# Two of ScalarE's three softmax exponentials moved behind expert work in a ViT tower kernel on one core

## The chip, the cores and the metric

The kernel runs on one core of a Trainium2 chip. The metric is the device time of one execution in microseconds (us), lower is better. Names of engines: TensorE (PE in the profile), VectorE (DVE), ScalarE (ACT), GpSimd (POOL), SyncE (SP).

## What is computed

Four blocks, each with a layer norm behind it, on 64 images of 64 tokens with 64 features (4096 tokens): a wavelet tokenizer with attention, a mixture of 8 experts, a recurrent attention over the state, and last the block that matters here, a graph attention that yields the gates of 4 experts:

```python
def _forward(x, edge_index, W_gat, att_src, att_dst, b_gat, ln_gamma, ln_beta, W1, b1, W2, b2):
    h = (x_flat @ W_gat).reshape(M, HEADS, NUM_EXPERTS)
    src = jnp.concatenate([edge_index[0], loops]); dst = jnp.concatenate([edge_index[1], loops])
    e = jax.nn.leaky_relu(a_src[src] + a_dst[dst], negative_slope=0.2)
    e_max = jax.ops.segment_max(e, dst, num_segments=M)
    ee = jnp.exp(e - e_max[dst])
    alpha = ee / (segment_sum(ee, dst)[dst] + 1e-16)
    agg = segment_sum(h[src] * alpha[:, :, None], dst) + b_gat
    scores = _layernorm(agg, ln_gamma, ln_beta).reshape(M, HEADS, NUM_EXPERTS).mean(1)
    topk_s, topk_i = jax.lax.top_k(scores, TOP_K)          # 2 of 4 experts
    w = jax.nn.softmax(topk_s, axis=-1)
    for ei in range(NUM_EXPERTS):
        g = jnp.where(topk_i == ei, w, 0.0).sum(-1)
        hh = jax.nn.gelu(x @ W1[ei] + b1[ei], approximate=False)
        out = out + g[..., None] * (hh @ W2[ei] + b2[ei])
```

The graph has 262144 edges among 16384 nodes. The kernel sees the tokens as 4096 nodes, sorts the edges by destination ahead of this block, and folds edges that lie outside into one "far" row.

## The kernel before

The program is written engine by engine: each engine has its own list of instructions in the order of the source, and semaphores tie them. There is no scheduler; what stands earlier in an engine's list runs earlier, and an instruction that waits holds all behind it on its engine.

The last stage, `graph_and_experts`, has two strands.

The *graph strand* works on a list of `PART` = 192 edges per partition, in `NCH` = 3 chunks of `CW` = 64. GpSimd gathers one row of the node table per edge and partition, one indirect DMA for each of the list's columns (L2051; 156 are asked for here). VectorE's `rows_of_chunk(j)` waits for the chunk's gathers, computes running maxima (L2324) and the exponents into the tile `E` (`edge_weight_and_decay`; last step L2337, semaphore `dif_s`), waits for ScalarE's exponential (`w_s`), multiplies (L2341) and scans (L2346, L2349) into `R` (`segment_rows`). SyncE writes each chunk of `R` to HBM (`segment_table`, L2025). Behind the third write GpSimd gathers the last row of each node (`node_rows`, L2062, 32 of them, 16 for each half of the nodes), and VectorE does for each half the merge (`merge_half`, L2357; its exponential is `rescale` on ScalarE, L2149), the gates (`gates_of`, L2371 to L2407, with ScalarE at L2154, L2156 and L2158) and the mixing of the experts.

The *expert strand* works on `NG` = 4 groups of 1024 tokens and `EXP1` = 4 experts. For each group and expert TensorE computes the first layer (`layer1`, L2079) into two banks, ScalarE applies the GELU to both (`hidden(g, e)`, L2128, into `masked_scores`). Then for four pieces i per group TensorE computes the second layer (`layer2`, L2089), ScalarE copies it out with the bias (`keep_features(i)`, L2134), TensorE turns it to tokens (`to_tokens`, L2096) and ScalarE copies that out (`keep_tokens(i)`, L2140, into `state_x`). Each step waits for the one in front, so TensorE can run ahead of ScalarE by only two or three banks. The expert outputs are needed first when the gates of the first half are ready (groups 0 and 1) and then for the second half (groups 2 and 3).

ScalarE's exponential of a chunk is

```python
def weights(k, j):
    act.wait_ge(dif_s, k * NCH + (j + 1))
    act.activation(E[:, :, :, :], E[:, :, :, :], ACT.Exp).then_inc(w_s, 1)
```

GELU, Exp and Sqrt live in different tables of ScalarE; where the function changes, a table load (ACT_TABLE_LOAD) is put in by the compiler. `last` is the last pass over the list; here it is pass 0, the only one.

## Time and profile before

| | |
|---|---|
| time, median of 3 runs | 820.31 us (819.95 to 826.86) |
| the profiled execution's own time | 826.86 us |
| its span (first to last instruction) | 824.9 us |
| busy: TensorE, VectorE, ScalarE, GpSimd | 424.0, 603.1, 268.3, 195.4 us |
| last gather of the list begins | 714.39 us |
| exponentials of the three chunks begin | 629.86, 684.42, 723.56 us |

Busy shares are of the whole span and mix stages with different limits; the stage of the change begins at about 511 us. Times in rows are counted from the first instruction of the profiled execution. "issue" is idle time for which the profile shows no releaser, "remote" one whose releaser it can't place.

### The profile page before, as it was taken

The page shows a single profiled execution, that of the slowest core. Times are in us where ns is not written, and L with a number is a line of the kernel's source. Part 1 is how long each engine was busy: PE and PEld are TensorE (multiplying, and loading weights), DVE is VectorE, ACT ScalarE, POOL GpSimd, SP SyncE. Part 2 cuts the span into 40 slices and gives each one's busy share as a digit, 9 for nine tenths or more (in the row PEclk, how much of TensorE's full clock was granted, in tenths as well). Part 3 has the DMA queues.
Part 4 walks back from the last instruction along what each step waited for, and adds up shares of the span by engine and source line. Part 5 has one row for each costly group of instructions (what it writes and reads, how often), then busy time and mean ns, then how long its engine had stood idle before and what let it go on. Part 6 is the DMA issues. An engine that isn't in the chain of part 4 may idle for free.

```text
span 824.9 us, 10421 instructions
## 1 busy us (share of the span) xinstructions
PE 424.0 (51%) x3409; PEld 306.5 (37%) x3409; DVE 603.1 (73%) x2087; ACT 268.3 (33%) x589; POOL 195.4 (24%) x202
## 2 busy tenths in 40 slices
PE   4996476585764687996965982572001000072000
PEld 4875466563663224564865942120000000031000
DVE  3999999958699899986889568699972005141387
ACT  2499587429112131214200132340001000063155
POOL 0100000000000000001000001777777777517500
PEclk9999669878567677998969596695555555577555
DMA  9200000010000000000100000111111212511002
GB/s 204 38 2 1 1 2 1 2 24 8 3 2 1 1 0 2 2 2 9 26 1 0 1 1 21 10 10 10 10 10 8 48 10 9 46 40 10 8 0 51
DMA packets 26681, 13.11 MB, mean 16 GB/s; under 512 B 21161, under 2 KB 25833, under 8 KB 26353
## 3 DMA queue, kind: packets, MB, share of 16 engines
q0 software_dynamic: 6016, 2.32, 4.4%
q1 hardware_dynamic: 17696, 9.04, 4.2%
q10 hardware_dynamic: 2904, 0.98, 0.8%
q8 instruction: 29, 0.48, 0.3%
q14 instruction: 36, 0.29, 0.1%
HBM read 8.43 MB, written 3.90 MB: 15 GB/s over the span
## 4 chain that ended last, share of the span: by engine, by line
issue 16%; DVE 14%; another core or an unknown queue 8%; PE 7%; ACT 3%; POOL 2%; DMA 1%; DVEq 0%; ACTq 0%; POOLq 0%
DVE state_x L1780 2%; POOL node_rows L2062 2%; PE bank L1602 2%; ACT masked_scores L2128 1%; DVE state_x L1777 1%; PE bank L1625 1%; PE bank L1614 1%; PE bank L2089 1%; PE bank L310 1%; PE bank L1592 1%; DVE list_raw L1446 1%; DMA list_by_scatter<-bin_slots 1%; DVE v_sums_and_norms L2433 1%; DVE list_sorted L1443 1%
## 5 line engine op out<-in xcount | busy, mean ns | idle before, releaser
L2051 POOL DMA_INDIRECT gathered<-node_table,list_src_i x156 | 156.8, 1005 | 157.1 <-issue 157.1
L437 ACT ACTIVATE dst_one_hot<-dst_lo,sign_edges 128x256 bf16<-128x256 bf16 x224 | 90.8, 511 | 16.6 <-PE bank L496 16.6
L2079 PE MATMUL bank<-h_features,e_w 64*128 64x512 f32 x64 | 27.4, 809 | 129.8 <-ACT masked_scores L2128 120.1
L496 PE MATMUL bank<-dst_one_hot 128*128 128x128 bf16 x1024 | 72.3, 244 | 39.3 <-DVE dst_one_hot L566 39.3
L496 PEld LDWEIGHTS bank<-dst_one_hot 128*128 128x128 bf16 x1024 | 71.0, 112 | 40.7 <-DVE dst_one_hot L566 40.3
L566 DVE TENSOR_SCALAR dst_one_hot<-dst_hi 128x256 bf16<-128x256 bf16 x512 | 76.1, 353 | 0.3 <-ACT edge_keys_then_tokens L421 0.3
L2079 PEld LDWEIGHTS bank<-h_features,e_w 64*128 64x128 f32 x64 | 11.5, 236 | 142.6 <-ACT masked_scores L2128 125.5
L2324 DVE TENSOR_TENSOR_SCAN edge_max_so_far<-before_penalty,edge_max_so_far,gathered 128x64 f32<-128x64 f32 x8 | 2.5, 370 | 64.9 <-DMA gathered<-node_table,list_src_i 64.9
L1080 ACT ACTIVATE z_then_h<-bank,e_B,e_A 128x512 f32<-128x512 f32 x32 | 23.0, 774 | 63.3 <-PE bank L901 63.3
L566 DVE TENSOR_SCALAR dst_one_hot<-dst_lo 128x256 bf16<-128x256 bf16 x288 | 42.6, 363 | 0.0
L2311 DVE TENSOR_REDUCE edge_dst<-v_sums_and_norms 128x192 f32<-128x6144 f32 x4 | 41.9, 10481 | 0.1
L2062 POOL DMA_INDIRECT node_rows<-segment_table,segment_end_i x32 | 30.6, 957 | 31.9 <-DMA segment_table<-segment_rows 22.4
L1206 DVE CUSTOM_DVE_ANT_0 rank_prod_then_keyed<-bank,bin_one_hot 128x128 f32<-128x128 f32 x160 | 34.5, 286 | 0.3 <-DVE slot_key L1198 0.3
L879 POOL PARTITION_ALL_REDUCE bin_max_all<-bin_max x1 | 0.3, 350 | 143.9 <-DVE bin_max L1220 143.9
L2096 PE MATMUL bank<-ident,v_sums_and_norms 128*128 128x128 f32 x64 | 12.3, 323 | 41.5 <-issue 32.0
L461 POOL PARTITION_ALL_REDUCE left_max<-left_keys x1 | 0.4, 352 | 137.2 <-DVE left_keys L587 137.2
L2145 ACT ACTIVATE edge_weight_and_decay<-edge_weight_and_decay 128x512 f32<-128x512 f32 x3 | 1.9, 629 | 92.5 <-issue 92.4
L926 PE MATMUL bank<-h_and_v_then_places,rank_prod_then_keyed 128*128 128x192 bf16 x320 | 30.0, 255 | 2.2 <-DVE rank_prod_then_keyed L1266 1.9
L926 PEld LDWEIGHTS bank<-h_and_v_then_places,rank_prod_then_keyed 128*128 128x128 bf16 x320 | 27.8, 102 | 8.5 <-DVE rank_prod_then_keyed L1266 7.3
L317 ACT COPY h_features<-bank 128x512 f32<-128x512 f32 x8 | 4.7, 586 | 74.1 <-PE bank L310 74.1
L2096 PEld LDWEIGHTS bank<-ident,v_sums_and_norms 128*128 128x128 f32 x64 | 7.9, 159 | 54.9 <-issue 37.6
L1274 DVE SCALAR_TENSOR_TENSOR res_and_probs_t_then_h2w<-bank,e_low,h_and_v_then_places 128x512 f32<-128x512 f32 x32 | 22.5, 746 | 5.4 <-PE bank L913 5.0
(453 smaller groups left out, 1097.9 us busy)
## 6 DMA issues: line engine op xcount, KB each, us to landing
gathered<-node_table,list_src_i POOLq DMA_INDIRECT x156
segment_table<-segment_rows SPq DMA_DIRECT2D x3, 768.0 KB
dst_one_hot<-in_L_ffn_edge_index SPq DMA_DIRECT2D x2, 1024.0 KB, 7.3
out_dram<-edge_keys_then_tokens SPq DMA_DIRECT2D x4, 256.0 KB, 2.9
images_then_col_weights<-in_x SPq DMA_DIRECT2D x2, 441.0 KB
images_then_col_weights<-in_x ACTq DMA_DIRECT2D x2, 441.0 KB
e_w<-in_L_ffn_W SPq DMA_DIRECT2D x6, 128.0 KB, 4.1
node_rows<-segment_table,segment_end_i POOLq DMA_INDIRECT x32
```

The lines of the kernel that those rows point to most:

```text
L437: ins = act.activation(hot[q % 2][:, :, 64 + HOTS + k, :], x, ACT.Sign, bias=edge[:, k:k + 1])
L496: ins = pe.matmul(G.bank[0][:, 0:P], hot[u][:, b, 0:64, i:i + PAIR], hot[u][:, b, 64:P, i:i + PAIR], start=False, stop=True, skip_group_ch ...
L566: ins = dve.tensor_scalar(hot[q % 2][:, :, at + v, :], x, float(v), None, ALU.is_equal)
L926: ins = pe.matmul(sent[:, k * SENT_RANKS:(k + 1) * SENT_RANKS], keyed[:, q % SEND_BUFS, k, i, :], place[:, q % SEND_BUFS, i, :], start=Fal ...
L1080: act.activation(H1[:, n % 2, u, :], G.bank[2 * (n % 2) + u][:, :], ACT.Relu, bias=w.par["B1"][:, q:q + 1], scale=w.par["A1"][:, q:q + 1]) ...
L1206: o.mark(dve.tensor_tensor_reduce(out=prod[:, t, :], in0=count, in1=hot[:, c, :], scale=1.0, scalar=0.0, op0=ALU.mult, op1=ALU.add, accum_ ...
L1274: dve.scalar_tensor_tensor(out=H2w[:, g % 2, u, q, :].rearrange("p (b f) -> p b f", f=T), in0=G.bank[4 + u][:, :].rearrange("p (b f) -> p ...
L2051: pool.indirect_dma_start(Gt[:, j, :], None, A["table"], bass.IndirectOffsetOnAxis(ap=G.src_i[:, j:j + 1], axis=0)).then_inc(gat[g // per_ ...
L2062: pool.indirect_dma_start(N[:, c, :], None, A["ends"], bass.IndirectOffsetOnAxis(ap=end_i[:, c:c + 1], axis=0)).then_inc(ends_in[c // H2], 16)
L2079: pe.matmul(G.bank[2 * (n % 2) + u][:, :], W1[r, e, :], G.hT[r, g * TILE:(g + 1) * TILE], start=True, stop=True).then_inc(l1_mm, 1)
L2096: ins = pe.transpose(G.bank[5 + i % 3][:, h * P:(h + 1) * P], G.by_feature[:, i % 3, h * P:(h + 1) * P], G.ident[:, :])
L2311: f.then(dve.tensor_reduce(AD[:, h, :], by_node.rearrange("p c n -> p n c"), AX_X, ALU.add))
```

## The change

Before, ScalarE has all three exponentials in one place of its list, in group 2 behind the first GELU pair. After, the first stays there, the second stands at the same place of group 3, and the third behind the last copy of group 3, ahead of `rescale(last, 0)`. Nothing else changes.

```diff
@@ -2192,9 +2192,8 @@
             hidden(g, 0)
             if g >= 1:
                 keep_tokens(4 * g - 1)
-            if g == NG - 2:
-                for j in range(NCH):
-                    weights(last, j)
+            if g >= 2:
+                weights(last, g - 2)
             for e in range(1, EXP1):
                 hidden(g, e)
             if g == 0:
@@ -2204,6 +2203,7 @@
                 if i > 4 * g:
                     keep_tokens(i - 1)
         keep_tokens(4 * NG - 1)
+        weights(last, NCH - 1)
         rescale(last, 0)
         gate(0)
         scaled_experts(0, 0)
```

On ScalarE, in group 2 (L2145 is the exponential, L2144 its wait with a register, L2128 the GELU), the difference of the two lists reads:

```order
 L2145 ACT_TABLE_LOAD
 L2145 ACTIVATE edge_weight_and_decay<-edge_weight_and_decay 128x512
-L2144 REGISTER_ALU
-L2145 ACTIVATE edge_weight_and_decay<-edge_weight_and_decay 128x512
-L2144 REGISTER_ALU
-L2145 ACTIVATE edge_weight_and_decay<-edge_weight_and_decay 128x512
 L2128 ACT_TABLE_LOAD
 L2128 ACTIVATE masked_scores<-bank,e_b 128x512 x6
```

The second and third exponential leave this place. Further down in the same list, at the start of group 3 (L2140 is the copy of the turned outputs):

```order
 L2128 ACTIVATE masked_scores<-bank,e_b 128x512 x2
 L2140 COPY state_x<-bank 128x4x128
+L2144 REGISTER_ALU
+L2145 ACT_TABLE_LOAD
+L2145 ACTIVATE edge_weight_and_decay<-edge_weight_and_decay 128x512
+L2128 ACT_TABLE_LOAD
 L2128 ACTIVATE masked_scores<-bank,e_b 128x512 x6
 L2134 ACTIVATE v_sums_and_norms<-bank,e_b_by_feature 128x512 x2
```

The second exponential stands here now, with a table load on either side. And at the end of the experts, ahead of the merge's exponential (L2148, L2149):

```order
 L2134 ACTIVATE v_sums_and_norms<-bank,e_b_by_feature 128x512
 L2140 COPY state_x<-bank 128x4x128 x2
+L2144 REGISTER_ALU
+L2145 ACT_TABLE_LOAD
+L2145 ACTIVATE edge_weight_and_decay<-edge_weight_and_decay 128x512
 L2148 ISA
-L2149 ACT_TABLE_LOAD
 L2149 ACTIVATE node_z<-node_z 128x2x64
```

The third exponential brings the table load that the merge's had. The lists of the other four engines are the same in both kernels.

## Rows read from the trace of the kernel before

**Rows 1.** GpSimd's gathers in order of time: start us, us, engine, line, operation.

```profile
511.30 1.29 POOL L2051 DMA_INDIRECT gathered<-node_table,list_src_i  x1 [109.89 <-issue]
...
632.92 3.53 POOL L2051 DMA_INDIRECT gathered<-node_table,list_src_i  x1 [0.30 <-issue]
...
714.39 0.94 POOL L2051 DMA_INDIRECT gathered<-node_table,list_src_i  x1 [0.30 <-issue]
737.74 0.94 POOL L2062 DMA_INDIRECT node_rows<-segment_table,segment_end_i  x1 [22.41 <-DMA segment_table<-segment_rows]
```

**Rows 2.** VectorE in order of time, last pass over the list (same columns).

```profile
630.52 1.23 DVE L2341 TENSOR_TENSOR segment_rows<-gathered,edge_weight_and_decay 128x1024 f32<-128x1024 f32 x1 [16.98 <-issue]
...
679.49 1.23 DVE L2324 TENSOR_TENSOR_SCAN edge_max_so_far<-before_penalty,edge_max_so_far,gathered 128x64 f32<-128x64 f32 x4 [43.22 <-DMA gathered<-node_table,list_src_i]
...
696.52 0.38 DVE L2349 TENSOR_TENSOR_SCAN segment_rows<-edge_weight_and_decay,segment_rows 128x64 f32<-128x64 f32 x1 [1.02 <-issue]
718.63 1.24 DVE L2324 TENSOR_TENSOR_SCAN edge_max_so_far<-before_penalty,edge_max_so_far,gathered 128x64 f32<-128x64 f32 x4 [21.73 <-DMA gathered<-node_table,list_src_i]
...
728.72 0.38 DVE L2346 TENSOR_TENSOR_SCAN segment_rows<-edge_weight_and_decay,segment_rows 128x64 f32<-128x64 f32 x1 [0.85 <-issue]
...
732.55 1.10 DVE L2349 TENSOR_TENSOR_SCAN segment_rows<-edge_weight_and_decay,segment_rows 128x64 f32<-128x64 f32 x4
758.87 0.56 DVE L2357 TENSOR_TENSOR node_rows<-node_rows,node_has_edges 128x384 f32<-128x384 f32 x1 [25.23 <-DMA node_rows<-segment_table,segment_end_i]
```

**Rows 3.** Chain that ended last: the DMA of the segment table, start us, us, what.

```profile
733.73 3.22 DMA segment_table<-segment_rows
```

**Rows 4.** ScalarE in order of time, from the first exponential on.

```profile
629.86 0.63 ACT L2145 ACTIVATE edge_weight_and_decay<-edge_weight_and_decay 128x512 f32<-128x512 f32 x1
684.42 0.63 ACT L2145 ACTIVATE edge_weight_and_decay<-edge_weight_and_decay 128x512 f32<-128x512 f32 x1 [53.93 <-issue]
723.56 0.63 ACT L2145 ACTIVATE edge_weight_and_decay<-edge_weight_and_decay 128x512 f32<-128x512 f32 x1 [38.51 <-issue]
724.21 1.28 ACT L2128 ACT_TABLE_LOAD   x1
...
739.42 3.61 ACT L2128 ACTIVATE masked_scores<-bank,e_b 128x512 f32<-128x512 f32 x6
...
756.69 1.28 ACT L2149 ACT_TABLE_LOAD   x1
761.57 0.31 ACT L2149 ACTIVATE node_z<-node_z 128x128 f32<-128x128 f32 x1 [3.59 <-issue]
```

**Rows 5.** ScalarE, table load ahead of the wait for the logits.

```profile
773.96 1.28 ACT L2158 ACT_TABLE_LOAD   x1
782.04 0.26 ACT L2158 ACTIVATE gate_exp<-gate_scores 128x64 f32<-128x64 f32 x1 [6.79 <-DVEq L2397]
```

**Rows 6.** ScalarE beside the gathers, experts of the first half.

```profile
545.69 3.61 ACT L2128 ACTIVATE masked_scores<-bank,e_b 128x512 f32<-128x512 f32 x6
557.95 0.69 ACT L2134 ACTIVATE v_sums_and_norms<-bank,e_b_by_feature 128x512 f32<-128x512 f32 x1 [8.65 <-remote]
562.86 0.69 ACT L2134 ACTIVATE v_sums_and_norms<-bank,e_b_by_feature 128x512 f32<-128x512 f32 x1 [4.22 <-PE bank L2089]
...
627.96 0.58 ACT L2140 COPY state_x<-bank 128x512 f32<-128x512 f32 x1 [8.76 <-remote]
```

**Rows 7.** TensorE, second layer of the experts just before those copies (same columns).

```profile
550.40 1.94 PE L2089 MATMUL bank<-masked_scores,e_w 128*64 128x512 f32 x8
```

**Rows 8.** VectorE, first and last step of the gates of each half.

```profile
763.68 0.34 DVE L2371 TENSOR_SCALAR node_den<-node_den 128x64 f32<-128x64 f32 x1
...
784.40 0.23 DVE L2407 TENSOR_TENSOR gates<-gate_exp,gate_s 128x64 f32<-128x64 f32 x1
...
796.03 0.20 DVE L2371 TENSOR_SCALAR node_den<-node_den 128x64 f32<-128x64 f32 x1
...
805.09 0.22 DVE L2407 TENSOR_TENSOR gates<-gate_exp,gate_s 128x64 f32<-128x64 f32 x1
```

## Prediction

> **What bounds the kernel now.** I read the page first and then, from 500 us on, the timelines of four engines and the chain of waits. VectorE has the largest share of the span, but not in this stage. The last stage hangs on GpSimd: 156 gathers, one by one, from 511.30 us to the last, which starts at 714.39 and takes 0.94 [rows 1]. That is 203.1 us for 155 steps, 1.31 us each, and nothing in the stage can shorten it but GpSimd being held up less. VectorE stands waiting for the gathers of the second chunk until 679.49 (43.22 us idle) and for those of the third until 718.63 (21.73 us idle) [rows 2]. From there the chain is short: VectorE's formulas of the third chunk, the exponential at 723.56 on ScalarE, the scans until 732.55 + 1.10 = 733.65, the write of the segment table (3.22 us), GpSimd's gathers of the node rows from 737.74 on, and the first half of them in VectorE's hands at 758.87 [rows 1 to 4]. Then the gates and the mixing of both halves, to the end.
>
> ScalarE is on this chain only through short things: the three exponentials of a chunk, one per half at the merge, and small ones in the gates. Its large work, the experts of groups 2 and 3, stands between 724.21 and 756.69 + 1.28 = 757.97 now, since the instruction stream holds it behind the third exponential [rows 4]. That lies beside the chain: the exponential of the merge starts at 761.57, with 3.59 us of idle time in front of it, released by VectorE and not by the experts.
>
> **The change part by part.** The three exponentials keep their order among themselves; the second now stands behind the rest of group 2 (and the first two GELUs and one copy of group 3), the third behind the rest of group 3. VectorE, TensorE, GpSimd and SyncE issue what they issued, in the same order. So the questions are how late ScalarE comes to the second and third exponential, what two more table loads cost, and what it is worth to have ScalarE free after the third.
>
> First, lateness. The first exponential ends at 629.86 + 0.63 = 630.49. What moves ahead of the second took from 724.21 to 739.42 before, table load included: 15.21 us. Add one load of 1.28 back to the exponential's table: ScalarE would be ready at 630.49 + 15.21 + 1.28 = 646.98. The second exponential can't start before its data, 684.42. Margin 37.4 us. What moves ahead of the third took from 739.42 to 756.69, 17.27 us; with a load at each end it is 19.83, from 684.42 + 0.63 = 685.05 to 704.88, and the third exponential's data are there at 723.56. Margin 18.7 us [rows 4]. Both moved pieces then lie in ScalarE's own idle time of 53.93 and 38.51 us; cost on the path 0. TensorE has nothing else to do in these stretches, so its part of the experts moves along with it. What waits behind ScalarE's moved work is only VectorE, at the two exponentials; the expert outputs are asked for from 784 us on, later than either order delivers them.
>
> Second, the loads. Before there are three in this part (one just ahead of the first exponential, and those at 724.21 and 756.69) [rows 4]; after there are five, one ahead of each exponential and one behind each of the first two, and none ahead of the merge's. Two more make 2.6 us. Whether a load waits with the instruction behind it is seen in the gates: the load starts at 773.96, 8.1 us before its exponential at 782.04, so it runs ahead of the wait [rows 5]. So it is hidden as long as the margins hold, cost 0; with the margins gone, 1.28 each. The Trainium skill, page "ScalarE: Activation LUTs", section "What ACT_TABLE_LOAD costs", adds a drain of about 1.4 us to each load. In this trace the load at 724.21 starts 0.02 us after the exponential in front of it ends, so no such drain is seen; with the drain, an estimate by that page, ScalarE would be ready some 3 us later at each exponential, which both margins still cover, and the sum stays.
>
> Third, ScalarE free after 724.2. The merge's exponential is released by VectorE at 761.57 in either order, so this gives 0. There is one stretch where relief could show: VectorE's scans of the third chunk have holes, one of 0.85 in front of 728.72 and two more of 0.33 and 1.02, 2.2 us in all, just when the experts restart. But the scans of the second chunk have the like, such as 1.02 in front of 696.52, with neither TensorE nor the experts at work [rows 2]. The nearer case is the second chunk, same instructions, so I take 0 and keep 2.2 us as a gain for the range. The one GpSimd delay I can tie to this stage's VectorE, a gather of 3.53 us at 632.92 while VectorE scans the first chunk [rows 1, 2], stays where it is, since the first exponential stays.
>
> Sum, against the profiled execution's own 826.86 (span 824.9 and 2.0 around it): 0 + 0 + 0. That execution is 6.55 above the median of the runs shown, 820.31; I carry the difference of zero over to the median: **820.3 us**.
>
> **Rivals.** *A, ScalarE is not back in time (slower).* The sum takes the pace of 724 to 757, but the moved work will run beside the gathers, where the trace shows quite another pace. After the six GELUs at 545.69 come eight copies out of PSUM, from 557.95 to 627.96; from the GELUs' end at 549.30 to the last copy is 78.7 us, 9.8 us each, though TensorE had delivered long before (the copy at 562.86 reads a bank that TensorE was done with at 552.34) and each copy takes 0.6 to 0.7 [rows 6, 7]. Before and after 557 the same gathers run, so I can't name what holds ScalarE. In the moved place the pace decides like this, with p for one copy: ahead of the second exponential two loads, eight GELUs and eight copies, 2.6 + 4.8 + 8p, against the 53.9 us there are (630.49 to 684.42), so p up to 5.8 costs nothing; ahead of the third 2.6 + 3.6 + 8p against 38.5 (685.05 to 723.56), so p up to **4.0**. Behind the late exponential wait VectorE's scans, the table's write and all that follows, so lateness goes to the end one for one. At p = 9.8 the second starts at 630.49 + 85.8 = 716.3 and the third at 716.9 + 84.6 = 801.5: 78 us late, 898 us. At 4.9, the best step of that stretch (557.95 to 562.86), the third is at 685.05 + 45.4 = 730.5, 6.9 late: 827. At 6, 17 late: 837. For A: it is the only row of experts beside long gathers. Against A: before 549 the same kinds of step beside the same gathers ran at full speed; from 743.03 (the GELUs' end) to 756.69 eight copies took 1.7 us each, partly beside gathers again, and 1.7 is under 4.0; during 557 to 609 VectorE ran its long reductions, which are over in the new place; and the 6.55 us by which the profiled execution is longer than the others' median say that part of such holes may not be there in a normal run.
>
> The Trainium skill, page "SBUF — State Buffer", section "SBUF: two separate sides", says that only VectorE and GpSimd share a pair of ports and that TensorE and ScalarE wait for no one. By it the gathers would leave ScalarE's copies alone, the moved work would run at 15 and 17 us as in the sum, and the result is 820.3; by the row of 9.8 us it is 898. The page speaks for the forecast and against A's mechanism as a port conflict, though not against another.
>
> *B, the holes go (faster).* The gates of the first half take from 763.68 to 784.40 + 0.23, 20.95 us, those of the second from 796.03 to 805.32, 9.29 us, with the same instructions [rows 8]. The first stand right behind the burst of experts, the second do not. If the burst is what makes the holes, moving it earlier gives up to 11.7 + 2.2 = 13.9 us: 806.4. Against it: the holes of the second chunk have no burst ahead, and the gates of the first half run beside GpSimd's second sixteen gathers, which stay. About half of it, 813, is the likelier size if B holds at all.
>
> *C, nothing moves that matters.* That is the forecast itself: all moved work was off the path and stays off it.
>
> **How the numbers follow.** Forecast, 0.63: 820.3, its own range 818 to 822 (2.2 us of gain, a load of 1.28 uncovered as loss). A, 0.27: 821 to 898, about a third of it below 835 by the pace. B, 0.10: 806 to 818. The range leaves out a few in a hundred below and A's worst half above: 812 to 840. A measurement of this kernel can tell about 1%, 8.2 us, from no change: faster, most of B, 0.08; slower, A without its mild end, 0.25; within 1%, 0.67.
>
> **What would show it.** In the changed profile: the second and third exponential each with their data (VectorE's last formula of the chunk under 1 us ahead of them), ScalarE idle in front of both; the experts' copies between 632 and 648 and between 686 and 704; ScalarE empty from 724 to 761; the last gather at about 714 as now. A shows as VectorE idle until a late exponential, with copies of ScalarE spread out between 636 and 716. B shows as gates of the first half near 10 us. I am wrong in the mechanism if the gathers themselves change their pace, or if the holes move to a place on the chain.

## The result: slower by 25 us

| | before | after |
|---|---|---|
| time, median | 820.17 us (819.95 to 826.86, 4 runs) | 844.95 us (842.63 to 850.65, 4 runs) |
| ratio | | 1.0299, 95% interval 1.0231 to 1.0368 |
| the profiled execution's own time | 826.86 us | 847.34 us |
| its span | 824.9 us | 845.4 us |
| exponentials of the chunks begin | 629.86, 684.42, 723.56 us | 672.15, 731.11, 746.24 us |
| gathers of the list | 511.30 to 714.39 + 0.94 us | 503.84 to 704.38 + 0.94 us |

ScalarE after, from the last GELU of group 1 on (timeline: start us, us, engine, line, operation, [idle time before it, what ended it]):

```profile
558.92 0.69 ACT L2128 ACTIVATE masked_scores<-bank,e_b 128x512 f32<-128x512 f32 x1 [4.91 <-DMA bin_slots<-empty_slots]
592.52 0.69 ACT L2134 ACTIVATE v_sums_and_norms<-bank,e_b_by_feature 128x512 f32<-128x512 f32 x1 [32.91 <-issue]
603.72 0.69 ACT L2134 ACTIVATE v_sums_and_norms<-bank,e_b_by_feature 128x512 f32<-128x512 f32 x1 [10.51 <-remote]
...
670.25 0.58 ACT L2140 COPY state_x<-bank 128x512 f32<-128x512 f32 x1 [9.48 <-remote]
...
672.15 0.63 ACT L2145 ACTIVATE edge_weight_and_decay<-edge_weight_and_decay 128x512 f32<-128x512 f32 x1
...
688.51 0.69 ACT L2128 ACTIVATE masked_scores<-bank,e_b 128x512 f32<-128x512 f32 x1 [4.94 <-DMA bin_slots<-empty_slots]
694.11 0.69 ACT L2128 ACTIVATE masked_scores<-bank,e_b 128x512 f32<-128x512 f32 x1 [4.91 <-DMA bin_slots<-empty_slots]
721.41 0.69 ACT L2134 ACTIVATE v_sums_and_norms<-bank,e_b_by_feature 128x512 f32<-128x512 f32 x1 [26.61 <-remote]
723.53 0.69 ACT L2134 ACTIVATE v_sums_and_norms<-bank,e_b_by_feature 128x512 f32<-128x512 f32 x1 [1.44 <-remote]
...
729.81 1.28 ACT L2145 ACT_TABLE_LOAD   x1
731.11 0.63 ACT L2145 ACTIVATE edge_weight_and_decay<-edge_weight_and_decay 128x512 f32<-128x512 f32 x1
...
746.24 0.63 ACT L2145 ACTIVATE edge_weight_and_decay<-edge_weight_and_decay 128x512 f32<-128x512 f32 x1
781.69 0.31 ACT L2149 ACTIVATE node_z<-node_z 128x128 f32<-128x128 f32 x1 [34.82 <-issue]
```

This is [rows 6] and [rows 4] in their new order. Until 670 each copy of 0.6 to 0.7 us has 9 to 11 us of idle time in front of it; the first copy of a group has 27 to 33. Of the six GELUs behind the first exponential two run at once, the third waits 1.9 us and the last three 4.9 each. Only at 723.5, some 18 us behind the last gather, does ScalarE run at the pace on which the prediction was built. VectorE (same columns), against [rows 2] and [rows 8]:

```profile
605.41 0.43 DVE L2337 TENSOR_TENSOR edge_weight_and_decay<-edge_weight_and_decay,before_penalty 128x256 f32<-128x256 f32 x1
...
698.32 0.42 DVE L2337 TENSOR_TENSOR edge_weight_and_decay<-edge_weight_and_decay,before_penalty 128x256 f32<-128x256 f32 x1 [2.75 <-remote]
731.77 1.23 DVE L2341 TENSOR_TENSOR segment_rows<-gathered,edge_weight_and_decay 128x1024 f32<-128x1024 f32 x1 [33.03 <-ACT edge_weight_and_decay L2145]
...
746.90 1.23 DVE L2341 TENSOR_TENSOR segment_rows<-gathered,edge_weight_and_decay 128x1024 f32<-128x1024 f32 x1 [3.11 <-ACT edge_weight_and_decay L2145]
...
779.00 0.56 DVE L2357 TENSOR_TENSOR node_rows<-node_rows,node_has_edges 128x384 f32<-128x384 f32 x1 [25.14 <-DMA node_rows<-segment_table,segment_end_i]
...
783.79 0.34 DVE L2371 TENSOR_SCALAR node_den<-node_den 128x64 f32<-128x64 f32 x1
...
804.87 0.22 DVE L2407 TENSOR_TENSOR gates<-gate_exp,gate_s 128x64 f32<-128x64 f32 x1
...
816.50 0.20 DVE L2371 TENSOR_SCALAR node_den<-node_den 128x64 f32<-128x64 f32 x1
...
825.55 0.22 DVE L2407 TENSOR_TENSOR gates<-gate_exp,gate_s 128x64 f32<-128x64 f32 x1
```

Its last formula of the first chunk (L2337) is done at 605.8 and the exponential comes 66 us later; that one still costs nothing by itself. The formulas of the second chunk are spread out with holes of 2.7 to 4.9 us, begin at 682.38 and are done at 698.7; then VectorE waits 33.03 us for the exponential. For the third it waits 3.11. The merge starts at 779.00, 20.1 us later than before, and from there on both kernels are alike (gates 783.79 to 805.09 = 21.3 us and 816.50 to 825.77 = 9.27, as in [rows 8]). Counted from the first gather, the merge is 27.6 us late (275.2 against 247.6); the stage began 7.5 us earlier here, ahead of anything that the change touches. A second profile of the changed kernel, on another chip (e12 below), has the three exponentials at 669.88, 729.94 and 745.29, so the picture isn't that of one execution. TensorE, at the last pair and the first second layer behind it:

```profile
696.85 3.68 PE L2089 MATMUL bank<-masked_scores,e_w 128*64 128x512 f32 x8
722.15 1.12 PE L2096 MATMUL bank<-ident,v_sums_and_norms 128*128 128x128 f32 x4 [21.62 <-ACT v_sums_and_norms L2134]
```

The eight matmuls are shown as done at 700.53, yet ScalarE's copy of their result starts at 721.41 and the following turning at 722.15. The span's ends of matmuls are modelled; what reaches ScalarE is some 20 us later than the trace shows. TensorE is held, too.

The ratios of the comparisons are meant to leave out slow executions, those more than 1.5% above the fastest of their kernel, so they aren't the quotients of the medians. In the later comparisons the kernel before took 816.0 to 840.7 us; where a reading depends on which of these are taken, the text gives them.

### The profile page after: what moved, and what is told of

Same layout as the page of the kernel before. It is cut to its first block, busy times and chain, and to the rows that moved or that the text cites. A ratio compares the mean times of both kernels' runs of the same rounds, so it can differ in the third digit from the quotient of the medians.

```text
span 845.4 us, 10423 instructions
## 1 busy us (share of the span) xinstructions
PE 439.8 (52%) x3409; PEld 309.3 (37%) x3409; DVE 601.5 (71%) x2087; ACT 272.7 (32%) x591; POOL 192.8 (23%) x202
## 4 chain that ended last, share of the span: by engine, by line
issue 13%; DVE 13%; PE 12%; another core or an unknown queue 10%; ACT 3%; POOL 2%; DMA 1%; DVEq 0%; ACTq 0%; POOLq 0%
PE bank L2079 3%; DVE state_x L1780 2%; PE bank L1542 2%; POOL node_rows L2062 2%; PE bank L2089 2%; PE bank L1562 1%; DVE state_x L1777 1%; ACT masked_scores L2128 1%; PE bank L1625 1%; PE bank L2096 1%; PE bank L1614 1%; PE bank L1602 1%; DVE v_sums_and_norms L2433 1%; PE bank L310 1%
## 5 line engine op out<-in xcount | busy, mean ns | idle before, releaser
L2051 POOL DMA_INDIRECT gathered<-node_table,list_src_i x156 | 154.3, 989 | 152.3 <-issue 152.3
L2341 DVE TENSOR_TENSOR segment_rows<-gathered,edge_weight_and_decay 128x1024 f32<-128x1024 f32 x3 | 3.7, 1225 | 103.1 <-issue 67.0
L2079 PE MATMUL bank<-h_features,e_w 64*128 64x512 f32 x64 | 42.5, 1060 | 59.3 <-issue 48.8
L2079 PEld LDWEIGHTS bank<-h_features,e_w 64*128 64x128 f32 x64 | 14.9, 299 | 81.6 <-issue 62.3
L2134 ACT ACTIVATE v_sums_and_norms<-bank,e_b_by_feature 128x512 f32<-128x512 f32 x16 | 11.0, 687 | 101.0 <-remote 58.4
L2128 ACT ACTIVATE masked_scores<-bank,e_b 128x512 f32<-128x512 f32 x32 | 20.6, 688 | 33.4 <-DMA bin_slots<-empty_slots 23.6
L2089 PE MATMUL bank<-masked_scores,e_w 128*64 128x512 f32 x64 | 25.6, 921 | 10.7 <-issue 10.7
```

The lines of the kernel that those rows point to most:

```text
L2051: pool.indirect_dma_start(Gt[:, j, :], None, A["table"], bass.IndirectOffsetOnAxis(ap=G.src_i[:, j:j + 1], axis=0)).then_inc(gat[g // per_ ...
L2079: pe.matmul(G.bank[2 * (n % 2) + u][:, :], W1[r, e, :], G.hT[r, g * TILE:(g + 1) * TILE], start=True, stop=True).then_inc(l1_mm, 1)
L2089: ins = pe.matmul(G.bank[5 + i % 3][rows_of(e), :], W2[:, 2 * pair + e, :], HH[:, u, 2 * pair + e, :], start=True, stop=True, skip_group_c ...
L2128: act.activation(HH[:, u, e, :], G.bank[2 * (n % 2) + u][:, :], ACT.Gelu, bias=b1[:, e:e + 1]).then_inc(gelu_s, 1)
```

## Experiments

Theories at the start: **M**, beside GpSimd's gathers something holds each instruction of the other engines; **P**, the wait is in PSUM or in the to and fro of semaphores between ScalarE and TensorE; **L**, one of the two moved exponentials alone, with its two table loads, makes the loss. The expectations call M also H or H1 and, later, metering.

**One exponential at a time.** The changed kernel with one of the two moves alone.

```diff
 e1:                                    e2:
-if g >= 2: weights(last, g - 2)       -if g >= 2: weights(last, g - 2)
+if g == NG - 2:                       +if g == NG - 2: weights(last, 0)
+    weights(last, 0)                  +if g == NG - 1:
+    weights(last, 1)                  +    weights(last, 1)
                                       +    weights(last, 2)
 (third stays behind group 3)          -weights(last, NCH - 1)  # at the end
```

> Edit: the first and second exponential stay in group 2 as before, only the third goes behind group 3. Theory H (while GpSimd gathers, ScalarE's instructions are held up by 5 to 33 us each, and run freely once the gathers end near 715): the rest of group 2 starts at 685, makes little way until 715, then both groups need about 28 us, so the third exponential comes at about 743 instead of 724, and the time is about 840. Rival theory R (the loss comes only from the second exponential, behind which VectorE's work piles up, and ScalarE would be fast behind it): third exponential in time, 820.

> Edit: the first exponential stays, the second and the third both stand in group 3 behind its first GELU pair; the rest of group 2 runs between the first and the second. Theory H: the rest of group 2 is held up as in the changed kernel, second exponential at about 730, third at 743 (VectorE's 12 us of the second chunk in between), behind it group 3 with 17 us, done at 762, about when the merge (at 779) needs ScalarE: time about 838 to 842. Rival R2 (the loss comes from the third exponential alone): 820.

Measured: e1 840.4 us, ratio 1.0103 (1.0023 to 1.0183); e2 847.4, ratio 1.0163 (1.0059 to 1.0266). In e1 the second exponential is on time (682.57), the third comes at 739.72; in e2 they come at 734.99 and 747.78. Each move alone costs a good part of the loss (both intervals reach below 2%), and the two don't add up, since both wait for the same held copies. L falls: e1 has as many table loads as the kernel before, and is slower.

**The gathers taken away.** In the changed kernel, then in the kernel before, a memset of the chunk in place of each gather, waited for.

```diff
-pool.indirect_dma_start(Gt[:, j, :], None, A["table"], ...).then_inc(gat[...], 16)
+pool.memset(Gt[:, chunk, :], 0.0).then_inc(spin_s, 1)
+pool.wait_ge(spin_s, j + 1)
+pool.sem_inc(gat[...], 16)
```

> Edit on the changed kernel: each of the 156 gathers of the list is replaced by a memset of the chunk's 128 x 1536 floats on GpSimd, one after the other, with the same semaphore counts; it leaves the gathering of the rows out. GpSimd is as busy as before but writes no descriptors. Theory H: ScalarE's copies run at 0.6 to 1.7 us each all through the experts, and both moved exponentials stand with their data. Rival P (it is TensorE's and ScalarE's own hand-over in PSUM, or VectorE's long reductions, that hold ScalarE): the copies stay at 5 to 11 us each.

> Edit on the kernel before: the same memsets in place of the 156 gathers as in the run on the changed kernel (whose span was 846.6 us); leaves the gathering out. If the change costs only by what the gathers do to the experts, the two agree within 1 us: about 846.6. Rival (the order of the exponentials costs by itself): shorter than 840.

Measured: 848.66 and 851.98 us (the memsets follow one another in 1.53 us, so the list is longer; the two compare with each other only). Without the list's gathers the new order costs nothing: e3's third exponential comes at 747.54, 5.0 us behind its last memset, and e7's at 749.57, also 5.0 behind. The kernel before is even 3.3 us behind: in e7 the last copies of group 3 fall beside the node rows' gathers, which stay, and hold the merge's exponential until 796.16, against 783.62 in e3. ScalarE of e3, the same copies as above (L2136 and L2142 here):

```profile
621.22 0.69 ACT L2136 ACTIVATE v_sums_and_norms<-bank,e_b_by_feature 128x512 f32<-128x512 f32 x1 [0.17 <-PE bank L2091]
621.81 0.58 ACT L2142 COPY state_x<-bank 128x512 f32<-128x512 f32 x1
622.82 0.69 ACT L2136 ACTIVATE v_sums_and_norms<-bank,e_b_by_feature 128x512 f32<-128x512 f32 x1 [0.43 <-PE bank L2091]
```

And the busy time of the engines in two stretches of the changed kernel and in one of e3 (columns as named in the line ahead; PEclk is TensorE's granted clock):

```profile
core 0: us, PE busy (x) PEld busy (x) DVE busy (x) ACT busy (x) POOL busy (x), PEclk, DMA share, GB/s
520.00:545.00 25.00, 18.66 (x53) 7.80 (x52) 22.17 (x20) 10.60 (x18) 19.52 (x19) 0.70 0.08 10
570.00:660.00 90.00, 8.35 (x24) 3.45 (x24) 35.41 (x16) 4.89 (x8) 68.24 (x72) 0.50 0.08 10
```

```profile
core 0: us, PE busy (x) PEld busy (x) DVE busy (x) ACT busy (x) POOL busy (x), PEclk, DMA share, GB/s
570.00:660.00 90.00, 14.00 (x48) 6.32 (x48) 45.79 (x38) 12.71 (x19) 79.82 (x58) 0.56 0.02 9
```

From 570 to 660 ScalarE does 19 instructions in e3 in place of 8, TensorE 48 matmuls in place of 24, at a mean clock of 0.56 against 0.50. So it isn't TensorE's clock that sets a copy every 10 us, and not PSUM or the handshake either, which are the same in e3. The first line shows something else: from 520 to 545, with the gathers under way, TensorE did 53 matmuls and 52 loads in 25 us. The hold doesn't begin with the list's gathers but some 45 us behind the first.

**What is counted, lengths or instructions?** e5 turns one of four token blocks (`for h in range(1)`, one matmul and one load of weights in place of four each). e4 and e6 put small copies from SBUF to SBUF on ScalarE between the first and second exponential of the kernel before:

```diff
+for i in range(48):                                   # e6; e4: 8 plain, 8 with
+    act.copy(G.raw[:, 4*i:4*i+4], G.ident[:, 0:4])    # a semaphore on itself
```

> Edit on the changed kernel: TensorE turns one of the four blocks of each piece (1 transpose instead of 4 ahead of each copy to tokens); it leaves three quarters of the turning out. Theory M (beside the gathers each instruction of TensorE needs about 1.3 us until its completion counts, so a step of 4 matmuls and 4 weight loads takes 10.5 us): the steps that had 4 transposes shrink from 10.5 us to about 3, the whole hold between the first and the second exponential from 59 us to about 35 to 40. Theory A (each instruction of ScalarE is held about 10 us, whatever TensorE issues): the copies stay 10.5 us apart.

> Edit on the kernel before: in the idle time of ScalarE between the first and the second exponential, 16 copies of 128 x 12 floats within SBUF, the first 8 free of any semaphore, the last 8 each counted on a semaphore of its own and waited for. Theory H1 (an instruction of ScalarE is held up beside gathers whatever it is): the first 8 also stand 5 to 10 us apart. Theory H2 (what is slow is the step over a semaphore): the first 8 run back to back in 2 us, the last 8 stand 5 to 10 us apart and the second exponential is late. Rival P (PSUM reads only): all 16 within 5 us, time 820.

> Edit on the kernel before: 48 copies of 128 x 4 floats within SBUF on ScalarE behind the first exponential, none with a semaphore. In the run with 16 copies the first 12 went through in 2 us and the last 4, counted on a semaphore, took 1.4, 1.4, 0.7 and 1.4 us. Theory M (a short burst is free, then each instruction costs 0.7 to 1.4 us beside gathers): some 12 to 30 fast, the rest 0.7 us or more apart, the 48 take 15 to 40 us. Theory S (only the counting on semaphores is slow): all 48 within 6 us.

Measured: e5 827.8, e4 835.4, e6 835.8 us. ScalarE of e5, behind a second layer (eight instructions of TensorE) and behind one turned block (two):

```profile
651.36 0.69 ACT L2134 ACTIVATE v_sums_and_norms<-bank,e_b_by_feature 128x512 f32<-128x512 f32 x1 [9.94 <-remote]
653.46 0.59 ACT L2140 COPY state_x<-bank 128x512 f32<-128x512 f32 x1 [1.42 <-PE bank L2096]
```

9.94 us of waiting behind eight, 1.42 to 2.84 behind two: the wait goes by the number of TensorE's instructions, 0.7 to 1.4 us each, a load of weights counting as one. From copy to copy in the changed kernel it is 10.5 to 11.2 us for eight, 1.3 to 1.4 each. ScalarE of e6:

```profile
661.84 1.79 ACT L2198 COPY list_raw<-ident 128x4 f32<-128x4 f32 x18
664.28 0.19 ACT L2198 COPY list_raw<-ident 128x4 f32<-128x4 f32 x1 [0.64 <-issue]
665.68 0.19 ACT L2198 COPY list_raw<-ident 128x4 f32<-128x4 f32 x1 [1.21 <-issue]
...
705.80 0.63 ACT L2145 ACTIVATE edge_weight_and_decay<-edge_weight_and_decay 128x512 f32<-128x512 f32 x1 [0.51 <-issue]
```

Eighteen copies run in 1.79 us, one behind the other. The other 30, of 0.19 us each, with nothing to wait for and no PSUM, take from 664.28 to 705.10: 1.41 us each. So P falls. It looks as if an engine had a small stock of instructions that run free, and then got one every 1.4 us. In e4, 12 run free and then come four at 1.2 us on average.

**What in the gathers does it?** In e9 each gather fetches 16 rows in place of 128 (`Gt[0:16, j, :]`); in e10 GpSimd makes a pause behind each, in e13 a smaller one.

```diff
 pool.indirect_dma_start(Gt[:, j, :], None, A["table"], ...).then_inc(gat[...], 16)
+for i in range(3):                                     # e13: once, 8 elements
+    pool.memset(G.spin[:, :], 0.0).then_inc(spin_s, 1) # 192 elements
+    pool.wait_ge(spin_s, 3 * j + i + 1)
```

> The changed kernel, but each of the 156 gathers fetches 16 rows in place of 128 (leaves seven eighths of the gathered rows out; the number of gathers, their order and their semaphores are as before). If what holds ScalarE and TensorE is the number of descriptors or the traffic of the gathers, the steps of the experts beside them lose most of their 10.5 to 11.2 us, down to the 1.7 us of the undisturbed stretch, and the time falls well under 845. If it is the number of GpSimd's gather instructions, or something that each has once, the steps stay at 9 to 11 us as long as the gathers keep their pace of 1.3 us, and get longer should the gathers follow one another faster.

> The changed kernel with three small memsets of a tile of its own on GpSimd behind each gather, each waited for, so that a gather is issued every 2 us or so in place of 1.3. All work is done; the list of gathers takes some 110 us longer and the kernel as a whole 80 to 110 more. What counts is the pace of the experts beside the gathers. If each gather holds the other engines for some time of its own, a step of the experts falls from 10.5 us to two thirds of that or less (7 or under), as the share of time with a gather under way falls. If the engines are held at a fixed step of 0.70 or 1.40 us per instruction as long as gathers go on at all, it stays at 10 to 11.

> The changed kernel with one memset of 8 elements on GpSimd behind each gather of the list, waited for: the pause between gathers grows from 0.30 to some 0.6 to 0.8 us. If what counts is that GpSimd leaves a pause at all, the experts' steps beside the gathers run undisturbed (1.6 us for a copy) as with 1.17 us of pause. If it is the rate of gathers, the steps fall only in part, from 10.5 us to 4 to 8. The list gets some 60 us longer either way.

Measured: e9 859.7 us, e10 974.1, e13 856.2. With an eighth of the rows the hold is just as it was. ScalarE of e9:

```profile
673.87 0.69 ACT L2134 ACTIVATE v_sums_and_norms<-bank,e_b_by_feature 128x512 f32<-128x512 f32 x1 [32.97 <-remote]
696.97 0.58 ACT L2140 COPY state_x<-bank 128x512 f32<-128x512 f32 x1 [11.21 <-remote]
...
716.60 0.58 ACT L2140 COPY state_x<-bank 128x512 f32<-128x512 f32 x1 [9.81 <-remote]
721.50 0.69 ACT L2134 ACTIVATE v_sums_and_norms<-bank,e_b_by_feature 128x512 f32<-128x512 f32 x1 [4.32 <-remote]
```

So it isn't the number of rows: it goes with the gather instructions, 1.15 us apart here. And the hold goes on long behind them: the last gather ends at 694.73, the last held copy comes at 721.50. With a pause of 1.17 us or more, nothing is left of it. GpSimd and ScalarE of e10 at the same time:

```profile
667.81 0.95 POOL L2052 DMA_INDIRECT gathered<-node_table,list_src_i  x1 [0.27 <-POOL spin_tile L2056]
668.76 0.90 POOL L2056 MEMSET spin_tile<- 128x192 f32 x3
669.93 0.95 POOL L2052 DMA_INDIRECT gathered<-node_table,list_src_i  x1 [0.27 <-POOL spin_tile L2056]
```

```profile
667.46 0.69 ACT L2138 ACTIVATE v_sums_and_norms<-bank,e_b_by_feature 128x512 f32<-128x512 f32 x1 [0.17 <-PE bank L2093]
668.05 0.58 ACT L2144 COPY state_x<-bank 128x512 f32<-128x512 f32 x1
669.06 0.69 ACT L2138 ACTIVATE v_sums_and_norms<-bank,e_b_by_feature 128x512 f32<-128x512 f32 x1 [0.43 <-PE bank L2093]
```

The copies of group 2 run at full speed with the gathers going on around them. In e10 I had expected a fall to two thirds or less if a gather held the others for a time of its own; by its letter that holds, but the hold went altogether, which neither of the two theories had. In e13 the pauses are 0.39 us, and every fourth 1.05, where GpSimd also checks the length of the list (start to start 1.34 and 1.99, mean 1.50; without pauses 1.25):

```profile
560.37 0.95 POOL L2052 DMA_INDIRECT gathered<-node_table,list_src_i  x1 [0.27 <-POOL spin_tile L2055]
561.32 0.12 POOL L2055 MEMSET spin_tile<- 128x8 f32 x1
562.36 0.95 POOL L2052 DMA_INDIRECT gathered<-node_table,list_src_i  x1 [0.93 <-POOL spin_tile L2055]
563.31 0.12 POOL L2055 MEMSET spin_tile<- 128x8 f32 x1
```

There too the experts run at full speed (copies from 618.59 to 624.84), and all three exponentials come with their data.

**Is it worth something?** e8 and e11 move only six and four GELUs of group 2 between the first and second exponential of the kernel before; e12 is the changed kernel again, on their chip.

```diff
 e8, e11:                               e14, e15, e16 (second half's node rows):
+weights(last, 0)                      +if c >= 16:
 for e in range(1, EXP1): hidden(g, e) +    pool.memset(G.spin, 0.0)...; pool.wait_ge(...)
+weights(last, 1); weights(last, 2)    e17, e18: the long pause behind c = 15, 19, 23, 27
 (e11: these behind e == 2)             and behind c = 15, 17, ..., 31
```

> Edit on the kernel before: only the six GELUs of group 2 (with TensorE's first layers) go between the first and the second exponential; the second and third still stand together, ahead of all copies. Theory M: 12 matmuls at about 1.4 us with their loads take some 35 us, less than the 50 there are, so both exponentials stay with their data; the burst behind the third exponential is 5 us shorter, and the merge is less often late: 2 to 8 us less than the kernel before in the same runs. Rival (any expert work beside gathers makes an exponential late): 5 to 20 us more.

> The kernel before with only four of the six GELUs of group 2 moved between the first and the second exponential; the second and third stand together behind them, the last two GELUs and all copies follow. By metering (5.6 us for a pair's step of one GELU beside gathers) the second exponential comes about 11 us earlier than with all six moved (697.21 there), that is with its data or 1 to 2 us late, the third on time; the copies of group 3 end a few us later than with six moved, but still ahead of the merge's exponential. So I expect it 0 to 5 us faster than the version with six, 0.983 to 0.992 of the kernel before. If that version's gain has nothing to do with the end of the copies, this one has a ratio of 1.00.

> The changed kernel again, beside the kernel before on this chip. By metering the lateness of the third exponential (20 to 25 us against the first profile) is its own, while the kernel before may itself be held at the copies of group 3 (up to 20 us), so the ratio lies between 1.01 and 1.03. If the first comparison was a matter of the chip, it is 1.00.

Measured: e8 829.4 us against 836.7, ratio 0.9918 (0.9880 to 0.9955). e11 830.5 against 835.5, ratio 1.0072 (0.9995 to 1.0149), undecided, where 0.983 to 0.992 was expected. e12 848.2, ratio 1.0162 (1.0088 to 1.0236), so it is slower on this chip as well.

e8's gain hangs on which executions of the kernel before it is held against. Beside e8 these took 819.7 to 829.7 us in three cases and 834.9 to 840.7 in ten; e8 took 824.3 to 830.2. Against the three alone e8 is not faster (ratio of the means 1.004; by the same count e1 is 1.018, e2 1.025, e12 1.030). What can be said is that e8 has none of the long executions.

e8's GELUs are held like all else (674.68, 680.27, 685.90, 690.81), but ScalarE is back in time: it waits 4.41 us ahead of the second exponential at 697.21, which comes 1.0 behind VectorE's formula. That formula is late, since VectorE is held too. The experts end earlier, ahead of the merge (last copy at 750.95, merge's exponential at 763.69). In the kernel before, they may not: e4 and e6 keep its order behind the exponentials, and there the last copies (779.84 and 780.45) hold the merge's exponential until 781.74 and 782.35, against 761.57 in [rows 4]. e11's last copies do the same (778.79, exponential at 780.69). These 20 us are about what lies between the short and the long executions of the kernel before, but no profile of a long one is there to show it.

e15 and e16 have e8's order of ScalarE; e14, e17 and e18 that of the kernel before.

> The kernel before with the same small pause behind each of the second sixteen gathers of node rows only. By metering, VectorE's gates of the first half, 20.95 us in the kernel before against 9.29 in the second half, run at 9 to 12 us; the second half's rows come 7 us later (16 times 0.4), about 785, so that of the 11.7 us some 5 to 8 are kept: ratio 0.98 to 0.995. By rival B of the prediction (the burst of experts makes the holes) the gates stay at 21 us and the ratio is 1.00.

> The six GELUs of group 2 between the first and second exponential (as in the version that came out at 0.992 of the kernel before) and the small pause behind the second sixteen gathers of node rows. By metering both gains add up: 0.975 to 0.99 of the kernel before. If the pauses do nothing, 0.992 again.

> As the run before it, with three memsets of 192 elements in each pause (1.17 us of pause). By metering the gates of the first half run at 9.3 us for certain, but the second half's rows come 18 us later than without pauses, about 798, and with them the second merge: no gain over 0.992, rather 0.99 to 1.00.

> The kernel before with the long pause (three memsets, 1.17 us between gathers) only behind the 16th, 20th, 24th and 28th gather of node rows: 3.5 us more for the second half's rows. If one longer pause in four is what freed the engines where the list had small pauses, the gates of the first half take 9 to 12 us and the second merge starts some 7 us earlier than now: 0.985 to 0.993. If the mean rate decides (1.47 us per gather here, 1.51 there, 1.34 where the hold stayed), much the same. If neither, the gates stay at 17 to 21 us and the ratio is 1.00.

> The same with the long pause behind every second gather from the 16th to the 30th: 7 us more for the second half's rows, mean rate 1.68 us. The gates of the first half take 9.3 to 10 us; the second merge then waits for its rows and starts 3 to 4 us earlier than now: 0.993 to 0.998.

| | ratio | gates of the first half | node gathers apart |
|---|---|---|---|
| e14 | 0.9962 (0.9924 to 0.9999) | 756.05 to 776.36, 20.3 us | 1.34 us |
| e15 | 0.9974 (0.9936 to 1.0012) | 762.59 to 779.91, 17.3 us | 1.34 us |
| e16 | 0.9995 (0.9955 to 1.0035) | 755.89 to 765.19, 9.3 us | 2.12 us and more |
| e17 | 0.9925 (0.9873 to 0.9977) | behind the gathers, 9.3 us | 1.47 us |
| e18 | 0.9964 (0.9916 to 1.0011) | 755.04 to 765.12, 10.1 us | 1.68 us |

VectorE of e14, with a pause of 0.39 us, and of e18, with 1.17 us behind every second gather, at the same instructions:

```profile
758.44 0.42 DVE L2381 TENSOR_TENSOR node_agg<-node_agg,gat_bias 128x256 f32<-128x256 f32 x1 [0.97 <-DVE node_agg L2378]
759.84 0.42 DVE L2382 TENSOR_REDUCE gate_s<-node_agg 128x16 f32<-128x256 f32 x1 [0.97 <-DVE node_agg L2381]
```

```profile
756.87 0.42 DVE L2381 TENSOR_TENSOR node_agg<-node_agg,gat_bias 128x256 f32<-128x256 f32 x1 [0.59 <-DVE node_agg L2378]
757.57 0.42 DVE L2382 TENSOR_REDUCE gate_s<-node_agg 128x16 f32<-128x256 f32 x1 [0.27 <-DVE node_agg L2381]
...
764.89 0.23 DVE L2412 TENSOR_TENSOR gates<-gate_exp,gate_s 128x64 f32<-128x64 f32 x1
...
778.03 0.56 DVE L2362 TENSOR_TENSOR node_rows<-node_rows,node_has_edges 128x384 f32<-128x384 f32 x1 [6.30 <-DMA node_rows<-segment_table,segment_end_i]
```

The long gates come from the gathers beside them, and pauses end them. In e14 the hold stays: my expectation of 9 to 12 us missed, a pause of 0.39 us alone isn't enough. e15 missed its expectation too (0.975 to 0.99). In e16 the gates gain 11 us and the second half's rows, late through the pauses, take them back (VectorE waits until 786.29). e18 lies between: 10.9 us less in the gates, and a wait of 6.30 us for the rows. Its profiled span of 811.6 us is the shortest of all profiles, its median 818.4 us against 827.5 on that chip, but the interval includes no change. In e17's profile the last copies were still held (766.87 and 771.83) and so the merge's exponential came at 773.72; whether one pause in four frees the gates it doesn't show, but the copies stayed held for some 20 us behind the first pause (751.8). An interval that leaves out 1 have e17 (0.9925), barely e14, and e8 with the reservation above; none is faster by 2%.

## Why the prediction was wrong

**The step that failed is the lateness**, "cost on the path 0". It priced the moved work (eight GELUs and eight copies ahead of the second exponential, six and eight ahead of the third) by the pace of 724 to 757, 15.21 and 17.27 us, when nearly no gathers ran. In its new place the last three GELUs came 5.6 us apart, the first copy at 721.41, 27.3 us behind the last GELU, and the other seven copies of the group only when the hold was over. The rival that the prediction put at 0.27 (A) has the right mechanism, and had the pace in hand: its 9.8 us per copy of [rows 6] came out as 11.1 (seven steps from 592.52 to 670.25). The argument that lowered A's chance, that undisturbed steps are to be seen beside the same gathers before 549, falls: the hold sets in some 45 us behind the first gather, once, and then stays until the list is through. "I can't name what holds ScalarE" should have left the row standing rather than the sum.

**A's own size was off, too.** At 9.8 us per copy it gave 898, and 845 was measured. It let the pace go on to the end, and the hold ends some 16 us behind the gathers. It also counted copies alone, though the last GELUs were held as well. What bounds the damage, read off afterwards, is: second exponential = end of the last gather (705.32) + 16 us of hold + 9.7 of free steps = 731.1; third = that + 15.1 (746.24), the free pace, 22.7 us behind the old 723.56. The merge is 20.1 us late: from the third exponential to the first gather of node rows it takes 11.7 us against 14.2 before, so the 2.2 us of holes that the prediction kept for its range do go. Those scans stood within 16 us of the last gather before, and now stand 41 behind it.

**The starting point was off as well.** The sum starts at 630.49, when the first exponential of the profile ends. That one, whose place the change does not touch, came at 672.15 here, and anywhere from 603.84 (e18) to 669.88 (e12) in runs that leave the list and all ahead of it alone, as the held copies in front of it fall. From 672.8 the 37.4 us of margin are gone even at the fast pace: 672.8 + 16.5 = 689.3 against 684.42, and against 677.0 if the data come 7.5 us earlier with the stage. So a part of the lateness was there before the change could act, though not the 42 us from 689.3 to 731.1.

**Right were** the table loads: the one at 729.81 takes 1.28 us, and the exponential follows at 731.11 without a drain, as the sum had it; they cost 1.28 each once there is no margin, as it said. Right also that the end follows the third exponential (22.7 us late, 20.1 at the merge, the holes being gone), that the list's gathers keep their pace (200.5 us from first to last against 203.1), and that the merge and gates don't change. **B fell**: the gates of the first half stay at 21.3 us though the burst of experts now lies elsewhere, and e16 and e18 show that the gathers beside them make the 11 us. The price of 11.7 us was right and hangs on the gathers. The gather of some 3.5 us did not stay in its place: it is at 675.16 here (3.58 us), again beside the first chunk's scans, which came later with the first exponential.

The rule of the Trainium skill's page "SBUF — State Buffer", section "SBUF: two separate sides", that TensorE and ScalarE never wait on anyone at the ports, gave 820.3. The 30 copies of e6 at 1.41 us each say that being free of port conflicts doesn't make ScalarE free beside the gathers; it may still hold for ports, since these were not told apart here. The hold isn't a longer instruction (0.19 us each), but a later start.

**Open** is what in the chip does it. It isn't the number of rows fetched (e9) and it needs gathers that follow one another closer than about 1.5 us (held at 1.15, 1.25 and 1.34, free at 1.50, 1.68 and 2.12; at 1.47 the copies stayed held). The 1.34 and 1.47 stood behind sixteen gathers at 1.25; a list at that pace from its start was not run. The Trainium skill, page "Runtime: NRT & Kernel Launch", section "Instruction fetch mechanics", says that each engine gets its instructions by a DMA queue of its own in blocks of 256. That gathers starve this supply would fit a stock that runs out and fills in pauses; a block of 256 doesn't fit a stock of 12 to 18 and a steady step of 1.4 us. The DMA records of the changed kernel speak against it as well: while its list is gathered, five blocks of instructions arrive, each in 0.3 to 0.9 us, and only one of them in the last 150 us, so none comes in step with the held instructions.

A backlog of gathers is the likelier picture: if something works each off in about 1.4 us, it falls behind at 1.25 us per gather and more so at 1.15, and in e9 the first held steps come at 526 in place of 549; below that rate it never falls behind, and at the end it needs some us to catch up. The end of the hold bears this out. The last held instruction comes at 730.82 in the kernel before, at 723.53 in the changed one and at 721.50 in e9:

```profile
730.82 1.81 DVE L2346 TENSOR_TENSOR_SCAN segment_rows<-edge_weight_and_decay,segment_rows 128x64 f32<-128x64 f32 x6 [1.02 <-issue]
```

That is 219.5, 219.7 and 219.1 us behind the first gather (511.30, 503.84, 502.42), though e9's last gather begins after 191.4 us and the others' after 203.1 and 200.5. In e8, e11 and e12 it is 219.6 (723.34), 220.0 (723.82) and 220.0 (722.74), in e17 216.3 (719.88). The 219 to 220 us divided by the 156 gathers are 1.41 us each, the step of e6's copies. What is behind isn't the data: in the kernel before VectorE has the third chunk at 718.63, 3.3 us behind the last gather, and is held until 730.82. Against the plain picture stands the onset: beside the node rows' gathers the first held copies come within 10 to 20 us. What it is that takes 1.4 us for a gather, and why the other engines get one instruction in that time, no run shows.

## What to carry to other kernels

Price moved work by the pace of the stretch into which it goes, not of the one from which it comes; if a row in the new surroundings shows a pace that can't be explained, let it carry the sum. Where GpSimd issues many indirect gathers one behind the other, look for this pace of 1.4 us per instruction of the other engines, TensorE's loads of weights too and whatever their length, for as long as 1.4 us times the number of gathers; if it is there, put few and long instructions beside them. If GpSimd has time to spare, pauses can give the others their speed back: here 1.17 us behind every second gather was enough.

## What the runs showed of the hardware

Beside gathers 1.15 to 1.34 us apart, ScalarE, VectorE and TensorE get about one instruction each per 1.4 us (steps of 0.70, 1.40 and 2.10 in e6) once 12 to 18 have run free on ScalarE. In the list this sets in some 45 us behind the first gather (24 in e9), beside the node rows' gathers within 10 to 20. It ends 219 to 220 us behind the first of 156 gathers, 1.41 us for each: 15 to 18 us behind the last one at 1.25 us apart, 27 at 1.15. A step of eight TensorE instructions takes 10.5 to 11.2 us, a GELU's four 5.6. The number of rows doesn't matter (16 or 128). With a pause of 1.17 us between gathers the hold is gone, and with 1.50 us from start to start on average as well. The records of TensorE's matmuls don't show it: they end up to 20 us ahead of the copy that reads them.
